# Moving VectorE's tile statistics behind the gate's logit copies in a pipelined attention and expert kernel

**Trace summary.** The page is one execution under the profiler, slowest core; times in us unless marked ns, Lnnn a source line. Parts: engine busy times, 40 slices in busy tenths (PEclk is TensorE's granted clock), DMA queues, the critical chain, the costliest instruction groups (busy, mean ns, idle before and its releaser), DMA issues.

```text
span 343.6 us, 7930 instructions
## 1 busy us (share of the span) xinstructions
PE 318.1 (93%) x3240; PEld 271.2 (79%) x3256; DVE 234.1 (68%) x528; ACT 138.3 (40%) x209; POOL 146.3 (43%) x190
## 2 busy tenths in 40 slices
PE   2499889999899999999899998999899999998995
PEld 2388678797788977798787977889787988777794
DVE  6798794658758495675947587584947677573554
ACT  2356644504363243622455053632436234632310
POOL 4454724840548105760258305580048500470443
PEclk9999999999999999999999999999999999999999
DMA  7300400005000130005000050002200030001201
GB/s 264 138 1 2 124 0 4 2 2 183 3 2 2 60 125 0 2 2 169 17 2 3 0 185 2 2 1 84 103 1 2 2 122 2 3 2 61 63 2 61
DMA packets 13907, 15.49 MB, mean 45 GB/s; under 512 B 672, under 2 KB 12976, under 8 KB 13872
## 3 DMA queue, kind: packets, MB, share of 16 engines
q1 hardware_dynamic: 13696, 14.94, 12.9%
q10 hardware_dynamic: 176, 0.05, 0.1%
HBM read 10.80 MB, written 4.19 MB: 44 GB/s over the span
## 4 chain that ended last, share of the span: by engine, by line
PE 71%; DVE 16%; issue 4%; ACT 4%; POOL 2%; DVEq 0%; POOLq 0%; ACTq 0%
PE ring L182 17%; PE ring L184 16%; PE ring L183 15%; DVE energy L680 5%; PE ring L268 5%; PE ring L263 4%; DVE e_neg L671 3%; DVE stats L643 2%; PE ring L191 2%; PE ring L197 2%; PE ring L216 2%; PE kv_bank L237 2%; DVE qT L674 1%; PE ring L305 1%; PE ring L251 1%
## 5 line engine op out<-in xcount | busy, mean ns | idle before, releaser
L966 POOL TENSOR_TENSOR h_lo<-h,h_hi 128x512 fp32r<-128x512 f32 x32 | 41.1, 1287 | 23.5 <-DVE h_hi L710 23.0
L923 POOL TENSOR_SCALAR eps_var<-mv 128x4 f32<-128x4 f32 x8 | 1.9, 236 | 101.6 <-DVE mv L649 101.6
L182 PE MATMUL ring<-xn_hi,w_hi 128*128 128x512 f32 x96 | 41.1, 428 | 2.4 <-DVE xn_lo L661 1.5
L680 DVE TENSOR_TENSOR energy<-ring,causal 128x512 f32<-128x512 f32 x64 | 39.5, 679 | 0.0
L184 PE MATMUL ring<-xn_hi,w_lo 128*128 128x512 f32 x96 | 38.6, 402 | 0.0
L183 PE MATMUL ring<-xn_lo,w_hi 128*128 128x512 f32 x96 | 38.6, 402 | 0.0
L183 PE MATMUL ring<-w_lo,h_hi 128*128 128x256 f32 x128 | 35.8, 280 | 0.0
L184 PE MATMUL ring<-w_hi,h_lo 128*128 128x256 f32 x128 | 35.8, 280 | 0.0
L182 PE MATMUL ring<-w_hi,h_hi 128*128 128x256 f32 x128 | 35.8, 280 | 0.0
L540 ACT ACTIVATE e_neg<-ring,cols 128x512 f32<-128x512 f32 x32 | 22.0, 690 | 34.1 <-PE ring L184 29.7
L563 ACT ACTIVATE h<-ring,h_bias 128x512 f32<-128x512 f32 x32 | 22.3, 696 | 31.5 <-remote 13.1
(11 more groups left out here) (130 smaller groups left out, 846.0 us busy)
## 6 DMA issues: line engine op xcount, KB each, us to landing
x_in<-in_x SPq DMA_DIRECT2D x8, 512.0 KB, 4.4
o<-in_x SPq DMA_DIRECT2D x8, 512.0 KB, 3.6
out<-o SPq DMA_DIRECT2D x7, 512.0 KB, 3.1
energy<-in_w_in SPq DMA_DIRECT2D x4, 256.0 KB, 4.8
energy<-in_w SPq DMA_DIRECT2D x2, 512.0 KB, 6.9
out<-o SPq DMA_DIRECT2D x2, 256.0 KB, 2.1
sq<-in_w_o SPq DMA_DIRECT2D x1, 256.0 KB, 7.4
cols<-in_cols ACTq DMA_DIRECT2D x1, 32.0 KB
```

Source lines behind the costliest of these rows:

```text
L182: pe.matmul(bk, w_h(k), x_h(k), start=(first and k == 0), stop=False, skip_group_check=skip)
L680: dve.tensor_tensor(energy[:, t, m, :].rearrange("p (c n) -> p c n", c=CH), bank(f"s{t}{m}", n)[:, :].rearrange("p (c x) -> p c x", c=CH), ...
L966: pool.tensor_tensor(h_lo[:, m, :], h[m % 2][:, :], f32(h_hi[:, m, :]), ALU.subtract).then_inc(s["h_lo"], 1)
```

**Starting point.**

| what | value |
|---|---|
| median of 3 runs | 345.05 us (344.06 to 345.36) |
| the profiled execution | 345.35 us, of which the span in the trace is 343.6 us |
| TensorE busy | 318.1 us, 93% of the span |
| VectorE busy | 234.1 us, 68% |
| GpSimd busy | 146.3 us, 43% |
| ScalarE busy | 138.3 us, 40% |
| length of a tick in the middle | about 39.8 us |

**Task.**

```
xn = (x - mean) / sqrt(var + 1e-5)
q, k = elu(xn Wq^T + bq), elu(xn Wk^T + bk);  u, v = silu(xn Wu^T + bu), silu(xn Wv^T + bv)
energy = (q k^T per head) * lower_triangular          # linear attention, 8 heads of 32
att = rms_norm(energy v) * scale;  attn = (u * att) Wo^T + bo
top1 = argmax(xn Wg^T)                                 # 8 experts, one per token
ffn = gelu((layernorm(xn) * s_e + b_e) W1_e + b1_e) W2_e + b2_e   of the expert top1
out = x + attn + ffn
```

**Patch.** In each tick that prepares a tile, VectorE's `norm_stats(m)` no longer stands between the elu of the queries and the second group of masks, but behind the four logit copies and ahead of the first gating product.

```diff
                 elu(n, "q", 1, bank("q1", i))
+                mask(i, 1)
+                for c in range(CH):
+                    logits_out(n, c, bank(f"v{c}", i))
                 if norm_next:
                     norm_stats(m)
-                mask(i, 1)
-                for c in range(CH):
-                    logits_out(n, c, bank(f"v{c}", i))
                 gated(i, 0, bank("att0", i))
```

More of the change, by code:

```diff
@@ L871, in tick @@
                 elu(n, "q", 1, bank("q1", i))
-                if norm_next:
-                    norm_stats(m)
                 mask(i, 1)
@@ L876, in tick @@
                     logits_out(n, c, bank(f"v{c}", i))
+                if norm_next:
+                    norm_stats(m)
                 gated(i, 0, bank("att0", i))
```

**After the run.** The edit saved 2.4% of the run time.

The changed kernel takes **336.56 us** (median of 6 runs, 336.29 to 337.74) against 345.01 us (6 runs, 344.06 to 346.18): ratio 0.976, interval 0.9736 to 0.9784. The profiled execution takes 336.6 us with a span of 334.8.

The account below looks back on a forecast made before the run. TensorE's queue was taken as the bound: 7.8 us from removed mask waits less 0.6 us charged for late xn gives 7.2 us, from 345.05 to about 337.9 us. Own range 336.9 to 338.7 us, full range to 340.8.

Parts of the forecast that it names:

- The bound: Whole span: TensorE, busy 93% at full granted clock, sets the time; only what holds TensorE counts.
- part 1: Masks move up in six ticks: TensorE's value product no longer waits for a mask, 7.8 us gained.
- Part 2: Statistics start 2.85 us later, behind the fourth logit copy; xn keeps 0.15 us of 4.3 us of slack.
- The charge at that place: At TensorE's weight load for xn: just-in-time arrival costs 0.1 us in each of six ticks, 0.6 us.
- What eats those 0.15 us: GpSimd's power and xn chunks overlapping VectorE's cast and expert choice: 0.06 to 0.22 us, about 0.15 likely.
- a stall of 0.22 us per tick: Upper end of the forecast's own range, from xn's overlap with VectorE: 338.7 us.
- The lower end of the range: Whole kernel: no stall at all and a little scatter of the runs, 336.9 us.
- The granted clock is at full in every slice, so nothing is to be had or lost there: Whole span: the granted clock neither adds to nor takes from the gain, no time counted.
- The blocked cast: Rival: the gating product's cast waits for GpSimd's power through the shared port; 338.8 to 341.8 us, chance 0.18.
- The slower rival: TensorE's wait moves to the transposes of xn: 345 us, up to 350 us if stretched more; chance 0.04.
- the change wouldn't do what it says: Rival: TensorE waits as long for a bank or silu at the fourth value product; 345 us, chance 0.03.

Follow-up runs that it names:

- the two doses of extra statistics: Changed kernel with one or three unused extra bn_stats chunks ahead of the four in ticks 0 to 5: 338.42 us and 342.67 us.
- the run with 0.60 us of margin: Changed kernel with the statistics moved up between the second group of masks and the logit copies: 337.10 us, ratio 0.9776.
- 1.04 us more: Changed kernel with three unused extra bn_stats chunks ahead of the four in ticks 0 to 5: 342.67 us, ratio 0.9925.
- 3.2 us more: Changed kernel with the statistics moved further back, behind the first gating product and its cast: four runs, 360.5 to 372.2 us.
- the kernel before, again: The kernel before the change, unedited, run once more beside itself: 345.21 us, ratio 1.0002.
- the run with one extra chunk: Changed kernel with one unused extra bn_stats chunk ahead of the four in ticks 0 to 5: 338.42 us, ratio 0.9807.

**Why the prediction was right and wrong.**

**The bound and part 1: right.** TensorE's queue was the bound, the wait for the mask its only repeating wait, and tick 6 a true control for it. Worked out: 7.8 us. Measured: 7.7 us by the places in two traces, and 305.05 - 297.37 = 7.7 us by the mean of the table's rows before (two) and changed (three), the start-up left out.

**Part 2, the places: right.** The statistics start 1.56 us behind the fourth value product (worked out: 1.57), and are held there by the silu, though only just: the four copies take 0.53 us, and 0.38 in tick 2 of the kernel before, where nothing held them. The gating product comes 0.31 us after VectorE is free (worked out: 0.39). The margin at xn is 0.18 us (worked out: 0.15 after the signal), and the two doses of extra statistics confirm it.

**The charge at that place: wrong.** The first step that failed is "What eats those 0.15 us". I took 0.15 us of overlap cost out of 0.06 to 0.22, and a restart of 0.1 us in six ticks, 0.6 us. In the trace the power takes 1.66 us for 1.65, the four chunks 2.18 for 2.17, and TensorE never waits. I priced the overlap by the largest stretch in the start-up, the 718 ns of the earlier trace rows. But by my own times cast and expert choice fall beside the power, and the nearer row was the power of the earlier trace rows, with 0.06 us. In this tick it was 0.01. Nor is the 0.06 a price of the overlap as such: in the start-up a scalar row of 128x512 on VectorE stood where the power ends, and in the ticks only rows of 128x32 do (last section). And the charge doesn't follow from its own numbers: 0.15 us of overlap against 0.15 us of margin is no wait, so no restart stands behind it, and the upper end, "a stall of 0.22 us per tick", leaves the margin out. Arriving just in time cost nothing either, as the run with 0.60 us of margin shows.

**The lower end of the range: too narrow.** The charge made the forecast 0.6 us too high, but it does not explain that the time lies below the range, whose lower end holds no charge. Without it the forecast is 345.05 - 7.8 = 337.3 us, and below that I allowed 0.4 us for scatter. The second step that failed is "The granted clock is at full in every slice, so nothing is to be had or lost there", which puts the start-up at nothing. The first scores of tick 0 start between 37.56 and 38.84 us in these profiles, with the same instructions ahead of them; the changed kernel's first profile has the earliest, 0.72 us ahead of the kernel before. Most of this comes from the place where TensorE's matmuls change from 0.43 to 0.23 us apart (last section). I had one profile, read its slices and not the distances of its matmuls, and didn't ask how much of its start-up was chance.

Three samples of the changed kernel gave 336.56, 337.23 and 337.58 us, two of them inside the range. Beside their kernels before (345.01, 344.84 and 344.62) they are faster by 8.5, 7.6 and 7.0 us, on average by the 7.7 of the six waits. So about 0.8 us of the first 8.5 reads as chance and not as the change.

**The rivals.** The blocked cast fell: the cast of 0.43 us stands inside a power that began 0.24 us before it. The rule of the Trainium skill, page "SBUF — State Buffer", section "Who interferes with whom", by which the second to issue "fully blocks", holds in these traces for GpSimd's instructions on whole tiles: 2.55 us for a scalar operation beside GpSimd's 2.44, and 0.86 when that was cut into pieces. It didn't hold for this power, which started first and yet let the cast through. The second gating product's cast is the control: the same instruction takes 0.83 us in tick 2 of the changed kernel, beside GpSimd's square of a whole tile.

```profile
133.60 1.27 POOL L962 TENSOR_TENSOR sq<-sq 128x512 f32<-128x512 f32 x1 [0.17 <-ACT sq L557]
...
134.33 0.83 DVE L706 CAST g_hi<-g 128x512 fp32r<-128x512 f32 x1
```

The slower rival is real as a mechanism, only its point was not reached: with 1.04 us more the wait moved to xn, and with 3.2 us more it was 18.7 us in six ticks. That the change wouldn't do what it says fell with the 0.86 us between the value products.

**What to carry to other kernels.**

Look for a part of the same trace that already runs in the new order (here the one tick without statistics): the distance between two of the bounding engine's instructions there is a better price than the idle time shown beside the wait, since it includes the restart. When a step moves back, work out the margin of the next consumer to a tenth of a microsecond, and charge it only where it comes out negative: a margin of 0.18 us cost nothing, 0.35 us more cost 0.2 us in each tick. Ask before forecasting how much of the difference between two runs can come from the start-up; here it is 1.3 us, as large as a sixth of the gain. Read the pace of the start-up from the distances of its matmuls, since the slices of the granted clock don't show it.

**What the runs showed of the hardware.**

**Start-up.** Matmuls of one form follow each other at 0.43 us (three at 1.28) up to some point and at 0.23 us (three at 0.70) behind it. The first of each three, in the kernel before, again:

```profile
17.50 0.63 PE L182 MATMUL ring<-xn_hi,w_hi 128*128 128x512 f32 x1
...
18.78 0.63 PE L182 MATMUL ring<-xn_hi,w_hi 128*128 128x512 f32 x1
...
20.06 0.63 PE L182 MATMUL ring<-xn_hi,w_hi 128*128 128x512 f32 x1
...
21.02 0.39 PE L182 MATMUL ring<-xn_hi,w_hi 128*128 128x512 f32 x1
...
21.72 0.39 PE L182 MATMUL ring<-xn_hi,w_hi 128*128 128x512 f32 x1
```

and in the changed kernel, where the step comes 2.9 us earlier:

```profile
16.15 0.63 PE L182 MATMUL ring<-xn_hi,w_hi 128*128 128x512 f32 x1
...
17.43 0.60 PE L182 MATMUL ring<-xn_hi,w_hi 128*128 128x512 f32 x1
...
18.35 0.39 PE L182 MATMUL ring<-xn_hi,w_hi 128*128 128x512 f32 x1
```

In the 13 profiles of this study that step lies anywhere from 17.9 to 20.8 us, and the first scores go with it: a straight line through the 13 pairs (my estimate) makes them 0.44 us later for each us that the step is later. The rest of their scatter comes from the first transfers, which end TensorE's first wait at 5.8 to 6.2 us.

The slices show the granted clock at full on both sides of the step. But the trace's record of the granted clock begins only there (at 17.87 us in the changed kernel, at 20.64 in the kernel before, again, and within 0.2 us of the step in all 13 profiles), and what lies ahead of the record counts as full in the slices. Matmuls of this size are 0.43 us apart also in the stretch granted 0.50 in the run with the statistics behind the gating product (148.56 to 149.84 for three). So the step reads as the rise of TensorE's clock from the lower of its levels to the upper; what sets its moment no run here shows.

**VectorE and GpSimd.** A power on GpSimd that started first did not hold a cast of VectorE. In the run with one extra chunk the order was the other way round: the cast began at 130.45 us, the power at 130.53, and the power took 1.85 us in place of 1.65.

```profile
130.45 0.43 DVE L709 CAST g_hi<-g 128x512 fp32r<-128x512 f32 x1
```

```profile
130.53 1.85 POOL L936 TENSOR_TENSOR rstd<-eps_var,inv_half_pow 128x8 f32<-128x8 f32 x1
```

The end of the power counts as well. In the start-up of the kernel with the statistics ahead of the logit copies a power due to end at 22.84 us (21.19 + 1.65) met a scalar row of VectorE that began at 22.64 and ended at 23.07, and it ended at 23.11:

```profile
21.19 1.92 POOL L933 TENSOR_TENSOR rstd<-eps_var,inv_half_pow 128x8 f32<-128x8 f32 x1
```

```profile
22.64 0.43 DVE L671 TENSOR_SCALAR e_neg<-e_neg 128x512 f32<-128x512 f32 x1
```

The power of the earlier trace rows is the same case: due at 23.07, it met a row that ended at 23.10, and ended at 23.13. It looks as if the power needs what the two engines share at its start and at its end and not in between, while the subtractions of whole tiles need it throughout; that was not tried apart.
